# A ViT block's state-space kernel: another order of loads and of every engine's work, and four small moves between engines

**Profile.** One profiled execution on the slowest core, in us unless ns is written; L12 is line 12 of the kernel. 1 busy time (PEld: TensorE's weight loads), 2 busy tenths in 40 slices (PEclk: granted clock), 3 DMA queues, 4 the chain that ended last, 5 costly groups with the idle time before them and its releaser, 6 DMA issues.

```text
span 110.0 us, 1864 instructions; the slowest of 8 cores (106.4 to 110.0 us)
## 1 busy us (share of the span) xinstructions
PE 96.5 (88%) x571; PEld 79.5 (72%) x571; DVE 67.6 (61%) x163; ACT 64.8 (59%) x168; POOL 57.9 (53%) x77
## 2 busy tenths in 40 slices
PE   5999669999799999999749999999999997785480
PEld 5998567999799999897533558775668797673360
DVE  0024310000186999999988169996999689884951
ACT  4011204107659999999999999975157203346840
POOL 6208300000000399999969939746998994116600
PEclk9999965699999999999997559999999999999755
DMA  3989999998303500000992000000000000000011
GB/s 76 297 209 281 203 388 370 299 302 230 133 0 51 215 4 0 0 7 3 182 295 80 0 0 0 0 0 6 0 0 0 0 0 3 0 0 3 0 34 47
DMA packets 3276, 10.23 MB, mean 93 GB/s; under 512 B 417, under 2 KB 1233, under 8 KB 3138
## 3 DMA queue, kind: packets, MB, share of 16 engines
q1 hardware_dynamic: 3248, 10.07, 31.9%
q10 hardware_dynamic: 18, 0.03, 0.1%
HBM read 9.68 MB, written 0.44 MB: 92 GB/s over the span
## 4 chain that ended last, share of the span: by engine, by line
PE 45%; ACT 24%; DVE 12%; DMA 11%; issue 4%; SPq 2%; POOL 1%; DVEq 0%; ACTq 0%
PE ps L1196 14%; ACT dec L660 13%; DMA wi<-w_in 11%; PE ps L1164 9%; PE ps L1086 9%; PE ps L1061 4%; ACT L578 2%; DVE y L973 2%; PE ps L1210 2%; ACT f L678 2%; DVE sm L986 2%; SPq L450 2%; PE ps L1098 1%; PE ps L1247 1%; ACT xc L620 1%
## 5 line engine op out<-in xcount | busy, mean ns | idle before, releaser
L535 POOL TENSOR_TENSOR rings<-rings,Cs 128x408 f32<-128x408 f32 (+2 forms) x30 | 31.9, 1076 | 30.1 <-ACT Cs L634 23.8
L864 DVE TENSOR_TENSOR_SCAN rings<-dec,ps 128x408 f32<-128x408 f32 (+2 forms) x30 | 30.9, 1052 | 2.5 <-PE ps L1196 1.8
L660 ACT ACTIVATE dec<-dlt,A 128x96 f32<-128x96 f32 (+1 forms) x96 | 29.0, 393 | 0.0
L1164 PE MATMUL ps<-rings,ident 128*128 128x255 f32 (+3 forms) x88 | 20.7, 383 | 0.1
L1164 PEld LDWEIGHTS ps<-rings,ident 128*128 128x128 f32 x88 | 15.9, 196 | 4.8 <-issue 2.6
L1196 PE MATMUL ps<-cw 85*128 85x425 f32 (+1 forms) x36 | 17.9, 621 | 1.4 <-ACT cw L645 1.4
L1086 PE MATMUL ps<-xinT,cw 128*128 128x128 f32 (+2 forms) x144 | 18.7, 291 | 0.2 <-ACT xinT L608 0.2
L1086 PEld LDWEIGHTS ps<-xinT,cw 128*128 128x128 f32 x144 | 18.0, 205 | 0.6 <-ACT xinT L608 0.6
L1196 PEld LDWEIGHTS ps<-cw 85*128 85x128 f32 x36 | 7.4, 216 | 6.6 <-issue 4.8
L790 DVE TENSOR_SCALAR xinT<-ps,head 128x136 f32<-128x136 f32 x6 | 1.9, 350 | 16.1 <-PE ps L1098 16.1
L1061 PE MATMUL ps<-xnT,wi 96*128 96x136 f32 x48 | 7.7, 321 | 1.9 <-DMA wi<-w_in 1.9
(11 more groups left out here) (126 smaller groups left out, 124.6 us busy)
## 6 DMA issues: line engine op xcount, KB each, us to landing
cw<-conv_w SPq DMA_DIRECT2D x4, 576.0 KB, 13.0
Cs<-c_rows SPq DMA_DIRECT2D x2, 680.0 KB, 7.1
raw<-f_in SPq DMA_DIRECT2D x1, 1024.0 KB, 17.9
wdx<-w_dtx SPq DMA_DIRECT2D x1, 720.0 KB, 19.0
Cs<-c_rows SPq DMA_DIRECT2D x1, 612.0 KB, 5.1
wi<-w_in SPq DMA_DIRECT2D x1, 576.0 KB, 12.0
row<-rows SPq DMA_DIRECT2D x1, 544.0 KB, 20.6
head<-first SPq DMA_DIRECT2D x1, 525.5 KB, 6.2
```

Source lines behind the costliest of these rows:

```text
L535: product = pool.tensor_tensor(h, h, flat(Cs[t][:, s0:s0 + ns, :]), ALU.mult)
L660: last = act.activation(to, src, ACT.Exp, scale=A[:, c, s:s + 1])
L864: dve.tensor_tensor_scan(ring[k % RING][:, 0:n], flat(dec[g][:, c, TILES_OF[g].index(t), s0:s0 + ns, :]), w, 0.0, ALU.mult, ALU.add).then_ ...
L1164: last = pe.matmul(bank(b, nc_ * M[t], P, cs[0] * M[t]), ident[:], h[:, :, r * M[t]:(r + 1) * M[t]], start=False, stop=(end and r == left ...
```

**Old kernel.**

| | before |
|---|---|
| time, median of 3 runs | 112.61 us (112.34 to 113.33) |
| the profiled execution's own time | 111.83 us |
| its span, slowest core (of 106.4 to 110.0) | 110.0 us |
| TensorE, weight loads, VectorE, ScalarE, GpSimd busy in the span | 96.5, 79.5, 67.6, 64.8, 57.9 us |
| chain that ended last: TensorE, ScalarE, VectorE, DMA | 45%, 24%, 12%, 11% |
| mean granted TensorE clock of that core | 0.908 |

**Task.**

```python
def reference(x, cls_tok, ...):                 # x (128, 3, 64, 64)
    h = tok(x, conv_w, conv_b, pos_table)       # patches 16x16 -> 192 features, 16 tokens an image
    h = concatenate([cls_tok for each image, h], axis=1)             # 17 tokens
    h = h + attn(layernorm(h), ...)
    h = h + ffn(layernorm(h), ...)

def attn(x, W_in, conv_w, conv_b, W_x, W_dt, b_dt, A_log, D, W_out, gamma, beta):
    x_inner, z = split(x @ W_in, 2)             # 384 each
    x_conv = silu(conv(x_inner, conv_w, 4 taps over the tokens, 384 -> 384) + conv_b)
    B, C = split(x_conv @ W_x, 2)               # 16 states each
    delta = softplus(x_conv @ W_dt + b_dt)
    A = -exp(A_log)                             # (384, 16)
    # over the tokens t of an image
    state = exp(delta_t[:, None] * A) * state + (delta_t * x_t)[:, None] * B_t[None, :]
    y_t = sum over states(state * C_t)
    y = (y + D * x_conv) * silu(z)
    return layernorm(y @ W_out) * gamma + beta

def ffn(x, w_in, g_in, w_out, g_out):           # twice: rmsnorm, 8-bit rounding of x, ternary rounding
    up, gate = split(bitlinear(x, w_in, g_in), 2)   # of w by its mean absolute value; 192 -> 2 x 512
    return bitlinear(silu(gate) * up, w_out, g_out) # 512 -> 192
```

**Modification.** The load of `w_in` goes ahead of the conv weights (`tap`), and that of the FFN's first weight (`raw1`) from before `w_dtx` to the very end. The input products of tile 1's last state group, (1, 2), three units, move from TensorE to VectorE. The D term of tile 0 moves from VectorE to TensorE. B of tiles 1 and 2 is turned by one transpose of the finished B rows in place of three products. The sums of absolute weights are made by one ScalarE instruction for each weight in place of two and one. All lists and PSUM banks are set anew; the diff shows the parts of them that are spoken of here.

```diff
--- before.py
+++ after.py
@@ -95,13 +95,14 @@
 
 SPLIT_SUMS = {(2, 2): ((0, 1), (2,))}
 PAIRED = {(0, 1), (0, 3), (2, 0), (0, 0)}
-PE_MADE = {(1, 2), (2, 1), (2, 2), (1, 0), (1, 1), (2, 0)}
+PE_MADE = {(1, 0), (1, 1), (2, 0), (2, 1), (2, 2)}
+FIRST_BY_DVE = [min([i for i in range(len(SG[t])) if (t, i) not in PE_MADE], default=-1) for t in range(NT)]
 TURNED = sorted({t for t, _ in PE_MADE})
 C_SELECTED = {(0, 0)}
 SPLIT = [any(g in NEEDS[t] and ((t, i) in C_SELECTED or (t, i) not in PE_MADE) for t in range(NT)
              for i in range(len(SG[t]))) for g in range(NG)]
 HALVED = {NT - 1}
-D_BY_PE = {1, 2}
+D_BY_PE = {0, 1, 2}
 DVE_WEIGHED = set()
 
 
@@ -126,101 +127,98 @@
...
-SP_ORDER = ['in0', 'in1', 'x1', 'tap1', 'wi', 'tap2', 'tap0', 'tap3', 'raw1', 'dtx', 'rows', 'raw2', 'wo']
+SP_ORDER = ['in0', 'in1', 'x1', 'wi', 'tap1', 'tap2', 'tap0', 'tap3', 'dtx', 'rows', 'wo', 'raw2', 'raw1']
 PE_BEFORE = {
-    0: [("warm", 19, 0, 7), ("emb", 0, 0, 4), ("emb", 0, 1, 4), ("emb", 1, 0, 5), ("turnx", 0, 0, 4),
-        ("turnx", 1, 0, 0), ("warm", 0, 0, 1), ("xin", 0, 0, 4), ("turnx", 2, 0, 2), ("conv", 0, 0, 6),
-        ("conv", 0, 1, 6), ("conv", 0, 2, 6), ("conv", 0, 3, 5), ("conv", 0, 4, 5), ("conv", 0, 5, 5),
-        ("conv", 0, 6, 6), ("conv", 0, 7, 5), ("warm", 0, 0, 1), ("w", 0, 0, 5)],
...
-    8: [("selB", 0, 2, 1), ("sum", 0, 0, 7), ("bT", 1, 0, 2), ("bc", 1, 0, 4), ("dt", 1, 0, 6), ("selB", 0, 3, 5),
-        ("bT", 2, 0, 0), ("w", 8, 0, 3)],
...
-    12: [("turnu", 1, 0, 3), ("turnu", 2, 0, 6), ("wsum", 0, 0, 0), ("w", 12, 0, 5)],
...
+    0: [("warm", 20, 0, 7), ("warm", 5, 0, 1), ("emb", 0, 0, 3), ("warm", 5, 0, 7), ("emb", 0, 1, 3),
+        ("emb", 1, 0, 5), ("turnx", 0, 0, 6), ("turnx", 1, 0, 4), ("xin", 0, 0, 6), ("turnx", 2, 0, 0),
+        ("conv", 0, 0, 3), ("conv", 0, 1, 3), ("conv", 0, 2, 3), ("warm", 0, 0, 7), ("w", 0, 0, 4)],
...
+    2: [("selB", 0, 1, 2), ("zero", 0, 2, 7), ("w", 2, 0, 3)],
+    3: [("conv", 1, 5, 0), ("zero", 0, 0, 7), ("z", 0, 0, 5), ("conv", 1, 6, 0), ("conv", 1, 7, 0), ("w", 3, 0, 6)],
...
+    10: [("selB", 0, 3, 4), ("bT", 1, 0, 0), ("sum", 1, 0, 7), ("w", 10, 0, 2)],
+    11: [("bT", 2, 0, 3), ("sum", 2, 0, 7), ("w", 11, 0, 6)],
+    12: [("zero", 0, 5, 7), ("turnu", 1, 0, 5), ("zero", 0, 3, 7), ("w", 12, 0, 3)],
...
+    17: [("selB", 1, 2, 1), ("out", 0, 0, 5), ("dterm", 1, 0, 7), ("w", 17, 0, 2)],
...
+    21: [("zero", 1, 2, 7), ("w", 21, 0, 4)],
...
+    len(UNITS): [("sum", 7, 0, 7), ("up", 0, 0, 1), ("sum", 8, 0, 7), ("sum", 9, 0, 7), ("sum", 10, 0, 7),
+        ("turn1", 1, 0, 1), ("out", 2, 0, 3), ("warm", 9, 0, 7), ("gate", 1, 0, 1), ("turn2", 0, 0, 5),
+        ("up", 1, 0, 2), ("turn1", 2, 0, 6), ("ffn2", 0, 0, 4), ("gate", 2, 0, 6), ("up", 2, 0, 2),
+        ("warm", 13, 0, 7), ("turn2", 1, 0, 2), ("turn2", 2, 0, 1), ("turn2", 2, 1, 0), ("ffn2", 1, 0, 2),
+        ("ffn2", 2, 0, 5), ("warm", 13, 0, 7)],
...
 DVE_BEFORE = {
...
-    4: [("d_term", 0)],
...
 ACT_BEFORE = {
-    0: [("keep_embedding", 0), ("normal_T", 0), ("normal_T", 1), ("keep_embedding", 1), ("x_inner", 0),
-        ("conv_silu", 0, 0), ("normal_T", 2), ("conv_silu", 0, 1), ("weight_sums", 0), ("conv_silu", 0, 2),
-        ("softplus", 0, 0), ("softplus", 0, 1), ("x_inner", 1)],
...
-    12: [("weight_sums", 2)],
+    0: [("keep_embedding", 0), ("normal_T", 0), ("keep_embedding", 1), ("normal_T", 1), ("x_inner", 0),
+        ("conv_silu", 0, 0), ("conv_silu", 0, 1), ("normal_T", 2), ("conv_silu", 0, 2), ("softplus", 0, 0),
+        ("softplus", 0, 1)],
...
+    3: [("keep_c", 0, 0), ("weight_sums", 0)],
+    8: [("weight_sums", 1), ("conv_silu", 1, 0), ("z_silu", 0), ("z_silu", 1)],
+    11: [("keep_b", 1), ("softplus", 1, 0), ("keep_b", 2)],
     13: [("keep_uT", 1)],
...
 POOL_BEFORE = {
...
@@ -341,7 +339,7 @@
         A = sb("A", [P, IC, STATE])
         mhalf = sb("mhalf", [P, 1])
         mround = sb("mround", [P, 1])
-        wsum = sb("wsum", [P, 4])
+        wsum = sb("wsum", [P, 2])
         ws = sb("ws", [P, 2])
         wsc = sb("wsc", [P, 2])
         res = [sb(f"res{t}", [P, HID]) for t in range(NT)]
@@ -378,7 +376,7 @@
             "in0_loaded in1_loaded x1_loaded kinds_loaded wi_loaded tap0_loaded "
             "tap1_loaded tap2_loaded tap3_loaded dtx_loaded wo_loaded raw1_loaded raw2_loaded rows_loaded "
             "act_step dve_step pool_step ones_set ident_built y_zeroed d0_added d1_added d2_added eye_made dec_zeroed mv_ready "
-            "rs_ready xn_ready beta_added wsum_zeroed wsum_ready ws_inverse f_rounded f_ready "
+            "rs_ready xn_ready beta_added wsum0_ready wsum1_ready ws_inverse f_rounded f_ready "
             "dtc_ready sp_ready delta_ready decay_ready w_ready h_ready  "
             "pC_ready summed mvA_ready rsA_ready mvF_ready rsF_ready s1_ready "
             "y_ready v0_weighed v1_weighed v2_weighed sumsq_ready rs2_ready s2_ready eps2_ready final_ready "
@@ -672,16 +670,16 @@
                                           scale=vec[:, V_D + c:V_D + c + 1])
                 last.then_inc(S[f"d{t}_added"], 1)
 
-            def weight_sums(n):
-                raw, f, i = pieces[n]
+            def weight_sums(i):
+                raw, f = ((raw1, f1), (raw2, f2))[i]
                 act.wait_ge(S[f"raw{1 + i}_loaded"], 16)
-                act.activation(f, raw, ACT.Abs, accum_out=wsum[:, (0, 2, 1)[n]:(0, 2, 1)[n] + 1]).then_inc(
-                    S["wsum_ready"], 1)
+                act.activation(flat(f[:]), flat(raw[:]), ACT.Abs, accum_out=wsum[:, i:i + 1]).then_inc(
+                    S[f"wsum{i}_ready"], 1)
 
             def weight_round(n):
                 raw, _, i = pieces[n]
                 act.wait_ge(S["ws_inverse"], 1)
-                act.wait_ge(S["wsum_ready"], n + 1)
+                act.wait_ge(S[f"wsum{i}_ready"], 1)
                 act.activation(raw, raw, ACT.Copy, bias=ROUND, scale=wsc[:, i:i + 1]).then_inc(S["f_rounded"], 1)
 
             def weight_level(n):
@@ -745,10 +743,6 @@
         def _(dve):
             own = Steps(dve, S["dve_step"])
             dve.memset(ones[:], 1.0).then_inc(S["ones_set"], 1)
-            dve.wait_ge(S["in1_loaded"], 16)
-            dve.tensor_copy(eye[:], vec[0:HC, V_EYE:V_EYE + 2 * STATE]).then_inc(S["eye_made"], 1)
-
-            dve.memset(wsum[:, 3:4], 0.0).then_inc(S["wsum_zeroed"], 1)
 
 
             for t in range(NT):
@@ -760,6 +754,11 @@
                 dve.memset(stx[e][:, COUNTED:STATS - 1], 0.0)
                 last = dve.memset(stx[e][:, STATS - 1:STATS], HID * EPS_NORM)
             own.then(last)
+
+            def make_eye(_):
+
+                dve.wait_ge(S["in1_loaded"], 16)
+                dve.tensor_copy(eye[:], vec[0:HC, V_EYE:V_EYE + 2 * STATE]).then_inc(S["eye_made"], 1)
 
             def moments(t, src, mean, place):
 
@@ -849,7 +848,7 @@
                     b = ready(dve, "selB", t, i)
                     take(dve, "w", k)
                     for h in NEEDS[t]:
-                        if i == 0 and c in [p[0] for p in PARTS[h]]:
+                        if i == FIRST_BY_DVE[t] and c in [p[0] for p in PARTS[h]]:
                             freed(dve, "dt", h, [p[0] for p in PARTS[h]].index(c))
                     dve.tensor_tensor(chunks(w, ns), chunks(bank(b, n), ns),
                                       u[:, c:c + 1, TCOL[t]].to_broadcast([P, ns, M[t]]),
@@ -1001,7 +1000,7 @@
                 dve.wait_ge(S["final_ready"], t + 1)
                 dve.engine_nop().then_inc(free("ffn2", t), 1)
 
-            stage = {"d_term": d_term, "quantise_first": quantise_first, "quantise_second": quantise_second, "keep_second": keep_second, "weigh_state": weigh_state,
+            stage = {"make_eye": make_eye, "d_term": d_term, "quantise_first": quantise_first, "quantise_second": quantise_second, "keep_second": keep_second, "weigh_state": weigh_state,
                      "keep_c": keep_c, "weight_scales": weight_scales,
                      "scan": scan, "first_moments": first_moments, "normalise": normalise,
                      "clamp_delta": clamp_delta, "make_delta": make_delta,
@@ -1112,11 +1111,9 @@
 
             def wsum_total(_, __, b):
                 take(pe, "wsum", 0, 0)
-                pe.wait_ge(S["wsum_zeroed"], 1)
-                pe.wait_ge(S["wsum_ready"], 3)
-                pe.wait_ge(S["ones_set"], 1)
-                pe.matmul(bank(b, 2), ones[:], wsum[:, 0:2], start=True, stop=False)
-                pe.matmul(bank(b, 2), ones[:], wsum[:, 2:4], start=False, stop=True).then_inc(ready_sem[b], 1)
+                pe.wait_ge(S["wsum0_ready"], 1)
+                pe.wait_ge(S["wsum1_ready"], 1)
+                pe.matmul(bank(b, 2), ones[:], wsum[:], start=True, stop=True).then_inc(ready_sem[b], 1)
 
             def select(name, first_row, t, i, b):
 
@@ -1167,13 +1164,10 @@
 
             def b_turned(t, _, b):
                 take(pe, "bT", t)
-                for g in NEEDS[t]:
-                    for p in range(len(PARTS[g])):
```

(100 more changed lines are left out.)

**Estimate beforehand.** Bound by w_in's load and first conv, then ScalarE (33 to 57 us), then TensorE (to 87). 3.5 - 1 + 1.5 + 1 = 5 us gained, less 1 for waits: 112.6 - 4 = 108.6 us, 8 in 10 between 105.8 and 111.4.

**Effect.** New time over old: 0.956, so faster.

The kernel after takes 107.42 and 107.70 us where the kernel before takes 112.56 (median; 112.34 to 113.33): the ratio is 0.956, 95% interval 0.952 to 0.960.

A forecast was written before the change was run, and what follows sets the result against it.

The forecast's parts named there:

- the front: Up to the first group's conv: earlier w_in closes TensorE's gap, xin and conv run at full clock; about 3.5 us gained.
- ScalarE's stretch: ScalarE from 33 to 57 us: the first weight's sum moves in from its idle front; about 1 us lost.
- new waits: Whole kernel: 1 us taken off the gain because the new lists may meet waits of their own.
- the clock from 57 us on: TensorE, 59 to 66.5 us: zero products ahead of unit 12 may bridge a pause; 3 us, counted by a third, 1 us.
- The moved units: TensorE, 57 to 87 us: three units' input products go to VectorE, 3.7 us less work, counted as 1.5 us gained.
- The tail: Kernel's end: reordered, 22 added idle products, the last 13 beside the final store; counted as nothing.

**Why the prediction was right, and where it was not.**

The main cause of the measured outcome is TensorE's granted clock. Before, TensorE of the slowest core waited in two places ahead of long work, 1.9 us for the load of w_in at 13 to 15 us, and 0.6 and 1.4 us for u and its turned copy between 54 and 57 us; behind each the clock was 0.50 for six to seven microseconds of full work. After, idle products take the place of these waits: those ahead of the embeddings hold TensorE back until w_in is there, those around the turning of u fill most of the second wait, and the clock is 1.00 throughout. The kernel before with nothing but such products added took 107.70 us, a ratio of 0.956, and the whole change has 0.956; the kernel after without its eight idle products at the second wait took 111.25. So the moved units, the load order, the transposes, the whole sums and the new lists are together worth nothing that shows beside the idle products (107.70 us with these alone, 107.56 with everything; the interval of the first is 1.2% either way). Of the 5.0 us, the second wait makes 3.7.

The kernel before tells the same by its cores, without any change. Over all its executions the cores with a mean clock of 0.906 to 0.909 took 109.8 to 111.6 us, those with 0.952 to 0.955 106.2 to 106.8, and two with 0.970 and 0.972 took 103.5 and 103.0: the less a core lost of its clock, the faster it was, down to below the kernel after, whose cores (104.8 to 105.7) pay for the warm products ahead of the embeddings. In the profiled execution of the kernel before, all eight cores waited 0.6 and 1.4 us at the turning of u, and only four of them fell behind it. Core 1, the slowest, and core 2, from 57 to 66.5 us (us, busy PE, PEld, DVE, ACT, POOL, granted clock, DMA share, GB/s), then the last tile's product with the gate, and for core 2 unit 12's first products ahead of it; core 1 first:

```profile
57.00:66.50 9.50, 9.37 (x18) 4.84 (x19) 5.42 (x9) 9.50 (x30) 7.30 (x9) 0.64 0.15 51
92.74 0.42 DVE L902 TENSOR_TENSOR u<-ps,gate 128x255 f32<-128x255 f32 x1
```

```profile
57.00:66.50 9.50, 9.50 (x37) 6.06 (x36) 7.16 (x11) 9.50 (x31) 9.29 (x10) 1.00 0.13 24
56.66 3.52 PE L1196 MATMUL ps<-cw 85*128 85x510 f32 x8 [1.43 <-ACT cw L645]
89.02 0.41 DVE L902 TENSOR_TENSOR u<-ps,gate 128x255 f32<-128x255 f32 x1
```

From unit 12's first product to that product with the gate, the four cores that fell took 35.6 us each and the four that did not 32.4: one fall costs 3.2 us in the old list. The kernel after takes 32.2 us for the same stretch, so at full clock its moved units and new lists are worth 0.2 us there.

The prediction was 108.6 us, from four terms: 3.5 us gained in the front, 1 lost in ScalarE's stretch, 1.5 gained by moving three units off TensorE, 1 by the idle products' keeping the clock (counted as a third of 3), less 1 for new waits. The total was within its range. That it came so near is in part luck: the front was put more than 2 us too high and the clock from 57 us on nearly 3 us too low, and the two errors largely cancel.

- **The front, 3.5 us predicted, 1.3 measured.** The gap did close and the clock did stay up: the input projection took 1.63 us in place of 3.06, the conv 8.34 in place of 9.77. But the step left out the warm products added ahead of the embeddings, 22 TensorE instructions of about 0.11 us in the only list that matters there. On the slowest core the input projection started at 17.31 us in place of 14.85, and the conv ended only 0.35 us sooner; by another order behind it ScalarE reached its copy of C at 35.56 us in place of 36.83, the 1.3 (1.8 by the medians of the cores). With these products cut back, undisturbed cores started the conv 1.8 us sooner than in the kernel after, reached the copy of C 3.6 us sooner than in the kernel before, and took 1.9 us less in all than the kernel after. In the kernel as it is the load of w_in is not the lever: with it put back behind tap 1 the kernel took 107.44 to 107.83 us, nothing lost. Without the warm products that was not tried.
- **ScalarE's stretch, 1 us lost, was right.** From the end of that copy to unit 12's first product it was 19.9 us before and 20.8 after; the passes over the weights in it take 2.7 us in place of 1.9.
- **The clock from 57 us on, counted at 1 us, was the main term.** The mechanism was named, its whole size of 3 us too, and then it was discounted by two thirds as uncertain. It is 3.7 us by the kernel after without its idle products at the turning of u (111.25 us), and 3.2 us between the cores of the kernel before.
- **The moved units, 1.5 us predicted.** In the new lists their place is worth about 2 us: with them back on TensorE, in a free bank, the kernel took 109.57 us at full clock. But in the old lists, with TensorE keeping them, idle products alone reach the same time. So the term is real within the new lists and buys nothing against the old: at full clock the stretch from unit 12 to the last product with the gate takes 32.4 us in the old lists with the units on TensorE, 32.2 in the new ones with them on VectorE, and 34.2 in the new ones with them on TensorE. The 1.5 us for the units less the 1 us for new waits came to 0.2 us there. What in the old lists makes room for these units is not shown.
- **The tail, counted as nothing, gave 0.8 us.** Its list has 35 warm products in place of 9, 26 more and not 22 as the prediction counted, and the clock stays at 1.00; before, it fell there behind a wait of 2.0 us that ended at 102.9 us. The last tile's turning and product, at the end of the chain, took 2.3 us at clock 0.50 before (the window from 104 to 106 us) and 1.5 us at 1.00 after. From the last tile's product with the gate to that product's end it was 14.4 us before and 13.6 after.

Two lines of the chain, before and after, carry the middle of this account: where tile 2's sums are through and VectorE multiplies them with the gate (start us, us, what).

```profile
92.77 0.39 DVE u L902
```

```profile
88.90 0.42 DVE u L901
```

3.9 us sooner, of which 0.4 were there at unit 12 (57.13 against 56.72) and 3.5 came in TensorE's stretch. With the tail that makes 4.6 us to the last product's end (107.15 against 102.53); the span shows 4.3.

The Trainium skill, page "TensorE: Matmul & The Clock Gate", section "What's actually happening", says that the lower clock is the engine's default and that activity releases it, which turns the usual reading round: there is no boost to be earned, but a brake to be kept off. This case's rows agree: the windows that lie wholly in one state show 0.50 or 1.00, and 0.50 comes behind pauses of TensorE. The Terms table of the same page gives the cost of a fall as the time at half rate times one half. By that, the kernel after without its eight idle products at the turning of u should lose about 5.1 us up to 66.5 us, an estimate from its windows (clock 0.94 for 7 us, 0.50 for 2, 0.51 for 7.5: 7 x 0.06 + 2 x 0.50 + 7.5 x 0.49). Measured from unit 12's first product to the same ten sum products it was 16.11 us in place of 11.26, 4.85 us more. The page and the trace agree. The whole kernel lost 3.7 us and not 4.85, as the traced core was 0.87 us ahead of the one that it is compared with from the front on (conv from 18.72 against 19.59 us).

**What to carry to other kernels.**

Where TensorE is the bound, read the granted clock of its stretch before counting its instructions, and look at what it did just ahead of a row at 0.5: a wait of one or two microseconds there can cost three or four. Products that add nothing, put exactly into such a wait, take the cost away; put ahead of work that is ready, they cost most of their own length, here 1.9 us per core for 22 instructions of 0.11 us. And a gain of a reworked schedule should be tried against the old schedule with the same filling before it is credited to the rework.

**What the runs showed of the hardware that was not expected.**

- Short pauses were enough: 0.33 and 1.36 us, with 0.5 us of work between them (the kernel after without its eight idle products), and from 56 to 57 us, just behind them, the clock was 0.57.
- The same program gives cores with and without the fall. Without the eight idle products six of 56 core spans kept clock 1.000 and took 104.4 to 104.8 us, the others 108.1 to 109.9. In one execution of the kernel before, with pauses of 0.6 and 1.4 us on every core, the clock from 57 to 66.5 us was 0.64 on four cores and 1.00 on the other four: the same pauses, and both outcomes.
- Nor did the length of one pause decide it: with the warm products cut back one core waited 1.4 us for its second load and kept clock 1.00, while in the kernel before a core that waited 1.0 us for w_in had clock 0.67 from 15 to 18.5 us.
- A wait of 2.0 us for one load on one core, in the front, became more than 6 us at that core's end (109.9 against a median of 103.1), most of it by the clock that fell behind the wait: its conv started 6 us later than the others' (22.94 against 17.0).
